# A tile scaled on ScalarE, gates split during the search, and experts with lists and transposes ahead

## The chip, the cores and the metric

One Trainium2 chip, and of it one core. The time is the device time of one execution of the whole program in microseconds (us). The kernel before takes 4244.7 us, the median of 3 runs (4243.14 to 4250.77).

## The reference

Two transformer layers on 16 sequences of 512 tokens, width 256. What matters here:

```python
# layer 0, for each of the 16 sequences
x1 = x + attn16x64(x) @ Wo          # 16 heads of 64, 4 key heads, rotary, distance bias, softmax
xn = layernorm(x); h = xn + mha16x16(rmsnorm(xn)) @ w_o     # a second attention, 16 heads of 16, causal
xf = rmsnorm(h)                                             # rows for the experts
# experts, for each sequence: top 2 of 8 experts a token; an expert keeps its 320 best tokens
logits = xf @ w_router; g, eidx = top_k(softmax(logits), 2)
vals, idx = top_k(masked_by_expert(g, eidx), 320)
y.at[tok].add((relu(xe @ w1[e]) @ w2[e]) * gate)
# layer 1: attention 16x16 and a token-shifted gated network
```

The kernel's own splitting and naming follow below. The expert stage gathers rows of `xf`, and adds its results to `x1` in DRAM.

## The kernel before, in words

The program has three stages with barriers between them: `layer0`, `experts` and `layer1`.

**Layer 0** works in frames of 128 beats, one frame per sequence and one more for the leftovers. Each engine has its own instruction stream, written out by hand: a loop over beats n with `f, r = n // 128, n % 128`, in which `if r ...` lines say what is issued in that beat. Engines run their streams in order and meet only through semaphores. Beats 0 to 63 of a frame compute the attention of 16 heads of 16, beats 64 to 127 (and the first beats of the next frame) that of the 16 heads of 64, called g. Its work comes in 32 pairs p: 8 groups of two heads and in each 4 query tiles qt = p % 4, of width 128, 256, 384 and 512 keys. For a pair and head i:

- PE makes the scores (`scores_g`, L683), DVE adds the bias and takes the maximum (`biased_max`, L989), ACT takes the exponential with its sum (`exponentials_g`, L1348), and DVE the reciprocal of both sums (`reciprocal_g`, L995).
- The probabilities are scaled by the reciprocal. `scaled_on_pool` says by whom: POOL (`scale`, L1526) has head 0 of all tiles and head 1 of tiles 2 and 3, DVE (L999) head 1 of tiles 0 and 1. `scaled` gives the semaphore and count that PE waits for.
- PE transposes the scaled tile (`turn_g`, L694), DVE copies head 0 out of PSUM (`copy_g`, L1008) and ACT head 1 (`copy_g`, L1358), and PE multiplies by the values (`values_g`, L711). A tile's transposes wait for the copy of the tile before it of the same head.

POOL also adds residuals, rotates queries and keys and takes a power for the next layer norm; ACT also copies projections.

In the last frame, from beat 98 on, a **search** finds per expert and sequence the gate of the 320th token, bit by bit: 15 rounds of two beats. In each DVE counts (`ask`, L1175), PE adds up over partitions (`add_up`, L842), and DVE keeps the bits (`keep_bits`). Four last steps (`choose_slots`, `add_up_last`, L847 to L853) turn it into slot numbers. `split_gates` (L1607 to L1613) writes each gate as three bf16 parts, on POOL, in beats 4 to 7 of the leftover frame. After PE's last transposes come 64 closing products with Wo (`fill_wo`, L752).

**The experts** run e = 0 to 7. DVE builds one-hot tables of slots in four quarters (`tables`, L223 to L229), in two buffers. PE multiplies them (`choose`, L263) to the list of an expert's tokens, ACT copies the list (L300), SP spreads it by DMA (L145), DVE makes indices (`indices`, L235 to L239), and POOL gathers the 320 rows by indirect DMA (`gather`, L167). PE transposes the rows (L273), ACT copies them (L314), PE makes the hidden layer (L284, Relu on ACT, L319) and the outputs (L290), ACT scales them by the gate (L326), and POOL adds them to DRAM (`scatter`, L180). On PE the order is: transposes of e, list of e + 1, hidden e, outputs e. SP loads the weights of expert e + 2 behind each list, and behind lists 3 and 4 the weights of layer 1. ACT also writes constant key rows for layer 1 (`key_rows`, L305).

Of the kernel before, what the change touches and what calls it, by code (L numbers as in the profile page):

```python
# [23 lines left out]
P = 128  # L24
B, T, D = 16, 512, 256
NT = T // P
# [23 lines left out]
def experts(nc, a, x1_d, xf_d, K, L):  # L50

    ctx = ExitStack()
    with ctx:
# [19 lines left out]
        KEPT = 6  # L73

# [18 lines left out]
        xeT = sb("xeT", [P, NC, CAP], F32)  # L93
# [7 lines left out]
        idx_ready, gather_out = sem("idx_ready"), sem("gather_out")  # L101
# [15 lines left out]
        with nc.Block() as block:  # L117
# [42 lines left out]
            def _(pool):  # L160

                def gather(e):
# [6 lines left out]
                    pool.sem_inc(gather_out, 1)  # L169
# [39 lines left out]
            def _(dve):  # L209
# [31 lines left out]
                tables(0, (0, 1, 2, 3))  # L241
# [12 lines left out]
            def _(pe):  # L254

                def choose(e):
                    if e >= E:
                        return
# [8 lines left out]
                choose(0)  # L267
                for e in range(E):
                    pe.wait_ge(gathered[e % 2], 48 * (e // 2 + 1))
                    for st in range(3):  # L270
# [4 lines left out]
                    choose(e + 1)  # L275
                    pe.wait_ge(xeT_copied, NC * (e + 1))
                    pe.wait_ge(weights[e], 32)
                    for f in range(FT):
                        if f == 1:
                            wait(pe, y_done, 3 * e)  # L280
                        if f == 3:
                            pe.wait_ge(h_done, FT * e + 1)
                        for c in range(NC):
                            m = nc.tensor.matmul(h_bank(f)[:, 0:CAP], w1[:, e % KEPT, c, f * P:(f + 1) * P], xeT[:, c, :], start=c == 0, stop=c == NC - 1)  # L284
                        m.then_inc(h_ready, 1)
                    for st in range(3):
                        q = sizes[st]
                        for f in range(FT):
                            pe.wait_ge(h_done, FT * e + (FT if st > 0 else max(f, 1 + st) + 1))
                            m = nc.tensor.matmul(y_bank(st)[0:q, 0:D], hT[:, f, st * P:st * P + q], w2[:, e % KEPT, f, :], start=f == 0, stop=f == FT - 1)  # L290
                        m.then_inc(y_ready, 1)

            @block.scalar
            def _(act):
# [11 lines left out]

                key_rows(0, 0)
                key_rows(0, 1)
                copy_table(0)
                key_rows(0, 2)  # L310
                for e in range(E):
                    act.wait_ge(xeT_ready, e + 1)
                    for c in range(NC):
# [2341 lines left out]
```

## Time and profile before

| | |
|---|---|
| median of 3 runs | 4244.7 us |
| profiled execution | 4247.6 us, span of its instructions 4245.9 us |
| mean granted PE clock | 0.98 of full |
| busy share of the span | PE 91%, DVE 71%, ACT 61%, POOL 57% |
| layer 0 | to about 2822 us of the span |
| experts | 2824 to 2973 us |
| layer 1 | from 2973 us |

Engines: PE is TensorE's matmul side and PEld its weight loads, DVE is VectorE, ACT is ScalarE, POOL is GpSimd, SP is the engine that issues most DMAs. A name such as L694 is a line of the kernel. A row's arrow (`<-`) with an engine and a line says what ended the idle time ahead of the instruction.

### The profile page before, as it was taken

To read this page: it belongs to the slowest core of one execution; us is meant where nothing else is said; L and a number is where in the kernel's file an instruction comes from. 1 tells how busy PE (TensorE), PEld (TensorE's weight loads), DVE (VectorE), ACT (ScalarE), POOL (GpSimd) and SP (SyncE) were. 2 spreads that over 40 slices of the span, in tenths; PEclk is the share of its full clock that TensorE was granted. 3 is DMA by queue.
4 is the path that set the end of the run, shared out by engine and by line. 5 is a ranking of instruction groups with operands and counts; after the bars stand their busy time and mean duration, and the time that the engine had idled before them with its cause. 6 is when DMAs were issued, how large, how long until landed. Compare 5 with 4: busy or idle time off the path is not lost. (4 is left out here: it accounts for less than half of the span.)

```text
span 4245.9 us, 105007 instructions
## 1 busy us (share of the span) xinstructions
PE 3878.1 (91%) x37020; PEld 2547.2 (60%) x37020; DVE 3016.7 (71%) x8878; ACT 2604.1 (61%) x6236; POOL 2399.8 (57%) x3856
## 2 busy tenths in 40 slices
PE   3999999999999999999999999868799999999998
PEld 1565656556556556565565566556566666666666
DVE  4676776767667767766777676773678778787776
ACT  2656556556566565565665655523577777777776
POOL 3657557566575565665765756436455555454452
PEclk8999999999999999999999999879899999999999
DMA  4323334243243333342432333214424324233230
GB/s 130 76 77 88 79 78 95 68 98 81 71 99 76 73 89 81 86 95 60 106 77 74 86 80 76 58 63 106 75 48 61 60 48 70 46 57 60 49 59 22
DMA packets 171255, 316.54 MB, mean 75 GB/s; under 512 B 24432, under 2 KB 114864, under 8 KB 165424
## 3 DMA queue, kind: packets, MB, share of 16 engines
q1 hardware_dynamic: 165616, 300.38, 33.1%
q0 software_dynamic: 3968, 5.25, 0.8%
q8 instruction: 301, 4.93, 0.5%
q10 hardware_dynamic: 1152, 4.19, 0.3%
q14 instruction: 218, 1.79, 0.2%
HBM read 126.38 MB, written 32.31 MB: 37 GB/s over the span
## 5 line engine op out<-in xcount | busy, mean ns | idle before, releaser
L1526 POOL TENSOR_SCALAR l_prob_wo<-l_prob_wo,l_recip_g 128x384 f32<-128x384 f32 (+3 forms) x768 | 927.6, 1218 | 296.2 <-DVE l_recip_g L995 292.2
L2082 DVE TENSOR_REDUCE l_neg_max<-l_bank 128x1 f32<-128x512 f32 x1024 | 680.8, 684 | 241.4 <-PE l_bank L1921 239.2
L2234 ACT ACTIVATE l_pts<-l_bank 128x512 f32<-128x512 f32 x1024 | 593.1, 596 | 296.7 <-PE l_bank L1936 287.8
L1348 ACT ACTIVATE l_prob_wo<-l_prob_wo,l_neg_max_g 128x128 f32<-128x128 f32 (+3 forms) x1024 | 571.1, 559 | 317.4 <-DVE l_neg_max_g L989 311.6
L976 DVE CUSTOM_DVE_ANT_0 l_bank<-l_bank,l_mask 128x128 f32<-128x128 f32 (+3 forms) x1024 | 501.1, 500 | 322.2 <-PE l_bank L632 314.1
L1340 ACT ACTIVATE l_pts<-l_bank 128x128 f32<-128x128 f32 (+3 forms) x1024 | 437.5, 436 | 420.4 <-PE l_bank L650 404.1
L989 DVE CUSTOM_DVE_ANT_0 l_prob_wo<-l_bank,l_bias 128x128 f32<-128x128 f32 (+3 forms) x1024 | 475.7, 483 | 275.4 <-PE l_bank L683 253.2
L694 PE MATMUL l_bank<-ident,l_prob_wo 128*128 128x128 f32 x2560 | 432.9, 285 | 80.4 <-POOL l_prob_wo L1526 35.0
L694 PEld LDWEIGHTS l_bank<-ident,l_prob_wo 128*128 128x128 f32 x2560 | 293.9, 143 | 313.4 <-issue 180.3
L1921 PE MATMUL l_bank<-next_ks,l_qs 96*128 96x512 bf16 x1024 | 393.1, 384 | 29.7 <-DVE l_neg_max L2082 22.9
L1936 PEld LDWEIGHTS l_bank<-l_qs,next_ks 128*128 128x128 bf16 x4096 | 303.6, 97 | 181.3 <-ACT l_pts L2234 30.6
L1936 PE MATMUL l_bank<-l_qs,next_ks 128*128 128x128 bf16 x4096 | 395.7, 219 | 0.9 <-ACT l_pts L2234 0.7
L683 PE MATMUL l_bank<-l_kT,l_qT 64*128 64x128 f32 (+3 forms) x2048 | 360.4, 466 | 20.9 <-DVE l_neg_max_g L989 17.8
L632 PE MATMUL l_bank<-l_ks,l_qs 96*128 96x128 bf16 (+3 forms) x1024 | 307.9, 306 | 50.1 <-DVE l_neg_max L976 49.8
L2324 POOL CAST next_max_parts<-l_neg_max 128x4 bf16<-128x4 f32 x256 | 71.2, 278 | 496.0 <-DVE l_neg_max L2082 496.0
L711 PE MATMUL l_bank<-l_pts,l_v 128*64 128x256 f32 (+1 forms) x3072 | 341.9, 359 | 2.5 <-ACT l_pts L1358 0.8
L725 PE MATMUL l_bank<-l_xnT,l_w 128*128 128x512 f32 x640 | 340.7, 615 | 0.7 <-ACT l_xnT L1395 0.7
L649 PE MATMUL l_bank<-l_qs,l_ks 128*128 128x128 bf16 x2560 | 310.3, 221 | 22.0 <-ACT l_pts L1340 20.8
L1514 POOL CAST l_max_parts<-l_neg_max 128x4 bf16<-128x4 f32 x256 | 49.5, 193 | 493.4 <-DVE l_neg_max L976 493.1
L649 PEld LDWEIGHTS l_bank<-l_qs,l_ks 128*128 128x128 bf16 x2560 | 197.5, 98 | 158.5 <-ACT l_pts L1340 61.8
L1358 ACT COPY l_pts<-l_bank 128x384 f32<-128x384 f32 (+3 forms) x531 | 218.6, 414 | 117.9 <-PE l_bank L694 115.5
L1950 PE MATMUL l_bank<-l_pts,next_vpad 128*32 128x128 f32 x8192 | 276.7, 275 | 3.9 <-ACT l_pts L2234 1.0
(278 smaller groups left out, 8081.3 us busy)
## 6 DMA issues: line engine op xcount, KB each, us to landing
l_bias<-bias SPq DMA_DIRECT2D x128, 512.0 KB, 4.5
l_qs<-parts SPq DMA_DIRECT2D x384, 64.0 KB
l_qs<-l_qs SPq DMA_DIRECT2D x90, 256.0 KB
l_x<-in_x SPq DMA_DIRECT2D x32, 512.0 KB, 4.7
l_kT<-l_bias SPq DMA_DIRECT2D x128, 128.0 KB, 3.3
l_qT<-l_arena SPq DMA_DIRECT2D x128, 128.0 KB, 3.1
l_qT<-l_bias SPq DMA_DIRECT2D x128, 128.0 KB, 3.0
l_prob_wo<-in_Wo SPq DMA_DIRECT2D x15, 1024.0 KB, 4.8
```

The source lines that it names most:

```text
L649: m = nc.tensor.matmul(to[:, j * P:(j + 1) * P], ks[:, h, j * P:(j + 1) * P], qs[:, h, qt * P:(qt + 1) * P], start=True, stop=j < qt)
L683: nc.tensor.matmul(G4[(v + i) % 4][:, 0:w], qT[half, g, qt * P:(qt + 1) * P], kT[half, g // 2, 0:w], start=True, stop=True).then_inc(s.g_s ...
L694: m = nc.tensor.transpose(PT[i][:, j * P:(j + 1) * P], prob[qt][:, i, j * P:(j + 1) * P], ident[:, :])
L976: nc.vector.tensor_tensor_reduce(S[u % 2][:, 0:w], S[u % 2][:, 0:w], mask[:, T - w:T], -1.0, 3.0e38, ALU.add, ALU.min, neg_max[:, k:k + 1] ...
L989: nc.vector.tensor_tensor_reduce(prob[qt][:, i, :], G4[v % 4][:, 0:w], bias[:, g % 2, i, T - w:T], -1.0 / ROOT, 3.0e38, ALU.add, ALU.min, ...
L1340: nc.scalar.activation(pts[:, q % 2, i, 0:w, :], TB[u % 2][:, 0:w * P].rearrange("p (j q) -> p j q", j=w), ACT.Exp, scale=DS ** -0.5).then ...
L1348: nc.scalar.activation(prob[qt][:, i, :], prob[qt][:, i, :], ACT.Exp, bias=neg_max_g[:, k:k + 1], scale=-1.0, accum_out=sums_g[:, k:k + 1] ...
L1526: nc.gpsimd.tensor_scalar(prob[qt][:, i, :], prob[qt][:, i, :], recip_g[:, k:k + 1], None, ALU.mult).then_inc(s.g_scaled, 1)
L1921: nc.tensor.matmul(S[n % SB][:, :], qs[b % 2][0:96, h, qt * P:(qt + 1) * P], ks[b % 2][0:96, h, :], start=True, stop=True).then_inc(s.scor ...
L1936: m = nc.tensor.matmul(TB[u % 2][:, j * P:(j + 1) * P], ks[b % 2][:, h, j * P:(j + 1) * P], qs[b % 2][:, h, qt * P:(qt + 1) * P], start=Tr ...
L2082: nc.vector.tensor_reduce(neg_max[:, n % (2 * UNITS):n % (2 * UNITS) + 1], S[n % SB][:, :], AX.X, ALU.max, negate=True).then_inc(s.max_rea ...
L2234: nc.scalar.activation(pts[:, q % 2, u % H, :, :], TB[u % 2][:, :].rearrange("p (j q) -> p j q", j=NT), ACT.Exp, scale=DS ** -0.5).then_in ...
```

## The change

It has four edits.

1. In g, the 512-wide tile of head 1 is no longer scaled by POOL but by ACT (`scale_wide`), at beat 68 + 2p, ahead of that beat's `copy_g`. POOL has five scalings a group instead of six.
2. `split_gates` goes from beats 4 to 7 of the leftover frame to beats 104, 110, 116 and 122 of the last frame, among the search rounds.
3. On PE, `add_up_last(1)` goes from beat 3 to beat 6 of the leftover frame, and `add_up_last(2)` from beat 5 to beat 8, behind the closing products of the first tile.
4. In the experts, PE's order is: hidden e, transposes of e + 1, a list (up to three ahead), outputs e. The transposes of expert 1 stay behind the outputs of 0. `xeT` has two buffers. POOL issues the gathers of experts 0 and 1 first and then that of e + 2 ahead of the scatter of e. DVE's tables follow a written order and no longer wait for `gather_out`.

```diff
+        LISTS_BEFORE_OUT = {0: 2, 1: 3, 2: 5, 3: 6, 4: 7}
+        LISTS_BEHIND_OUT = {1: 4}
+        TABLES_BEFORE = (((1, 0, 2),), ((1, 2, 4), (2, 0, 2)), ((2, 2, 4), (3, 0, 3)), ((3, 3, 4), (4, 0, 4)),
+                         ((5, 0, 4),), ((6, 0, 4),), ((7, 0, 4),), ())
-        xeT = sb("xeT", [P, NC, CAP], F32)
+        xeT = sb("xeT", [P, 2, NC, CAP], F32)
...
                 gather(0)
+                gather(1)
                 for e in range(E):
-                    if e + 1 < E:
-                        gather(e + 1)
+                    if e + 2 < E:
+                        gather(e + 2)
                     scatter(e)
...
                 for e in range(E):
-                    cut = 2 if e == 0 else 3
-                    if e + 1 < E:
-                        tables(e + 1, range(0, cut))
+                    for which, first, last in TABLES_BEFORE[e]:
+                        tables(which, range(first, last))
                     indices(e)
-                    if e + 1 < E:
-                        dve.wait_ge(gather_out, e + 1)
-                        tables(e + 1, range(cut, NT))
...
+                def turn_rows(e):
                     pe.wait_ge(gathered[e % 2], 48 * (e // 2 + 1))
+                    wait(pe, xeT_copied, NC * e)
...
+                def hidden(e):
                     pe.wait_ge(xeT_copied, NC * (e + 1))
                     pe.wait_ge(weights[e], 32)
                     for f in range(FT):
-                        if f == 1:
-                            wait(pe, y_done, 3 * e)
+                        if e > 0 and f in (1, 2):
+                            pe.wait_ge(y_done, 3 * (e - 1) + f)
...
+                choose(0)
+                choose(1)
+                turn_rows(0)
+                for e in range(E):
+                    hidden(e)
+                    if 0 < e < E - 1:
+                        turn_rows(e + 1)
+                    if e in LISTS_BEFORE_OUT:
+                        choose(LISTS_BEFORE_OUT[e])
+                    outputs(e)
+                    if e in LISTS_BEHIND_OUT:
+                        choose(LISTS_BEHIND_OUT[e])
+                    if e == 0:
+                        turn_rows(1)
...
                 key_rows(0, 2)
+                key_rows(0, 3)
+                key_rows(1, 0)
+                copy_table(1)
+                copy_rows(0)
                 for e in range(E):
...
+                    if 0 < e < E - 1:
+                        copy_rows(e + 1)
+                    if e in LISTS_BEFORE_OUT:
+                        copy_table(LISTS_BEFORE_OUT[e])
...
-                    if 0 < e < 6:
-                        key_rows(*divmod(e + 2, NT))
+                    if e in LISTS_BEHIND_OUT:
+                        copy_table(LISTS_BEHIND_OUT[e])
+                    if e == 0:
+                        copy_rows(1)
+                    if 1 < e < 5:
+                        key_rows(1, e - 1)
...
         def scaled_on_pool(p, i):
-            return i == 0 or p % NT > 1
+            return i == 0 or p % NT == 2
+
+        def scaled_on_scalar(p, i):
+            return i == 1 and p % NT == 3
...
-                    if 2 * ROUNDS < k < 2 * ROUNDS + 6 and k % 2:
-                        add_up_last((k - 2 * ROUNDS) // 2)
+                    if k == 2 * ROUNDS + 1:
+                        add_up_last(0)
...
+                        if f == B and r == 6:
+                            add_up_last(1)
                         if f == B and 8 <= r < 12:
                             for j in range(4):
                                 fill_wo(f - 1, r - 8, j, 1)
+                            if r == 8:
+                                add_up_last(2)
...
+                def scale_wide(b, p):
+                    act.wait_ge(s.g_recip, BEATS * b + p + 1)
+                    v = prob[p % NT][:, 1, :]
+                    nc.scalar.activation(v, v, ACT.Copy, scale=recip_g[:, 2 * p + 1:2 * p + 2]).then_inc(s.g_scaled_a, 1)
...
+                        if r >= 68 and r % 2 == 0 and scaled_on_scalar((r - 68) // 2, 1):
+                            scale_wide(f, (r - 68) // 2)
...
-                    if f == B and 4 <= r < 8:
-                        split_gates(r - 4)
+                    if f == B - 1 and r in (104, 110, 116, 122):
+                        split_gates((r - 104) // 6)
```

## Rows read from the trace of the kernel before

**Rows 1.** The page's part 1: busy us, share of the span, instructions of each engine.

```profile
PE 3878.1 (91%) x37020; PEld 2547.2 (60%) x37020; DVE 3016.7 (71%) x8878; ACT 2604.1 (61%) x6236; POOL 2399.8 (57%) x3856
```

**Rows 2.** Busy time by stretch: stretch, length, PE, PEld, DVE, ACT, POOL, clock, DMA share.

```profile
997.00:1088.00 91.00, 84.16 (x638) 53.70 (x635) 62.86 (x239) 64.13 (x198) 70.10 (x60) 1.00 0.41 88
...
2880.00:2900.00 20.00, 16.91 (x123) 13.24 (x120) 9.28 (x17) 6.24 (x12) 13.88 (x10) 0.83 0.66 162
```

**Rows 3.** Who waited for whom: us in total, times, longest, over the whole run.

```profile
PE l_bank L694 <- POOL l_prob_wo L1526: 35.0, 58, 1.1
...
PE moe_bank L273 <- DMA moe_xe<-xf,moe_idx_in: 20.6, 7, 11.1
```

**Rows 4.** PE in order of time in one frame's g half: start, us, instruction, [idle before].

```profile
1036.72 0.91 PE L694 MATMUL l_bank<-ident,l_prob_wo 128*128 128x128 f32 x5 [0.68 <-POOL l_prob_wo L1526]
...
1047.90 0.63 PE L694 MATMUL l_bank<-ident,l_prob_wo 128*128 128x128 f32 x2 [0.44 <-POOL l_prob_wo L1526]
...
1067.84 1.13 PE L683 MATMUL l_bank<-l_kT,l_qT 64*128 64x512 f32 x4 [0.98 <-DVE l_neg_max_g L989]
...
1077.28 0.55 PE L694 MATMUL l_bank<-ident,l_prob_wo 128*128 128x128 f32 x3 [1.10 <-POOL l_prob_wo L1526]
...
1091.32 0.66 PE L694 MATMUL l_bank<-ident,l_prob_wo 128*128 128x128 f32 x4 [0.22 <-POOL l_prob_wo L1526]
```

**Rows 5.** POOL in order of time, in that frame.

```profile
1033.56 4.58 POOL L1526 TENSOR_SCALAR l_prob_wo<-l_prob_wo,l_recip_g 128x512 f32<-128x512 f32 x4
...
1038.75 6.17 POOL L1526 TENSOR_SCALAR l_prob_wo<-l_prob_wo,l_recip_g 128x384 f32<-128x384 f32 x5 [0.61 <-DVE l_recip_g L995]
```

**Rows 6.** Groups of instructions by form: count, busy us, mean ns of one, idle before.

```profile
L1526 POOL TENSOR_SCALAR l_prob_wo<-l_prob_wo,l_recip_g 128x512 f32<-128x512 f32 x256 | 399.8, 1569 | 7.7 <-DVE l_recip_g L995 7.2
...
L1348 ACT ACTIVATE l_prob_wo<-l_prob_wo,l_neg_max_g 128x512 f32<-128x512 f32 x256 | 184.2, 720 | 80.5 <-DVE l_neg_max_g L989 77.7
...
L1411 ACT CAST parts<-l_arena 128x512 bf16<-128x512 f32 x58 | 35.3, 609 | 0.0
```

**Rows 7.** ACT and PE in order of time, groups 0 and 5 of that frame.

```profile
1009.56 0.35 ACT L1358 COPY l_pts<-l_bank 128x256 f32<-128x256 f32 x1
...
1010.14 0.82 PE L694 MATMUL l_bank<-ident,l_prob_wo 128*128 128x128 f32 x6
...
1064.19 0.36 ACT L1358 COPY l_pts<-l_bank 128x256 f32<-128x256 f32 x1
...
1064.69 0.52 PE L694 MATMUL l_bank<-ident,l_prob_wo 128*128 128x128 f32 x3
```

**Rows 8.** POOL and PE in order of time, end of layer 0.

```profile
2798.70 2.38 POOL L1607 CAST parts<-gate_of 128x512 bf16<-128x512 f32 x1
...
2799.72 0.59 PE L850 MATMUL l_bank<-l_ks,parts 128*128 128x1 f32 x2 [2.41 <-DVE l_ks L1198]
...
2807.84 14.05 PE L752 MATMUL l_bank<-l_qs,l_outT 128*128 128x256 f32 x64 [0.72 <-issue]
```

**Rows 9.** PE in order of time in the experts; last line: landing of gathers (L167).

```profile
2845.51 1.52 PE L273 MATMUL moe_bank<-ident,moe_xe 128*128 128x128 f32 x6 [11.13 <-DMA moe_xe<-xf,moe_idx_in]
...
2863.27 2.46 PE L263 MATMUL moe_bank<-moe_record,moe_is_high 128*20 128x80 bf16 x64
...
2865.66 4.57 PE L284 MATMUL moe_bank<-moe_xeT,moe_w 128*128 128x320 f32 x16
...
2870.07 5.49 PE L290 MATMUL moe_bank<-moe_w,moe_hT 128*128 128x256 f32 x24
...
2894.70 4.44 PE L263 MATMUL moe_bank<-moe_record,moe_is_high 128*20 128x80 bf16 x64
...
2954.02 4.57 PE L284 MATMUL moe_bank<-moe_xeT,moe_w 128*128 128x320 f32 x16 [0.84 <-ACT moe_xeT L314]
...
2958.43 5.49 PE L290 MATMUL moe_bank<-moe_w,moe_hT 128*128 128x256 f32 x24
...
DMA to landing us min/median/max: 2.5/3.4/6.6
```

More of the change, by code:

```diff
@@ L100, in experts @@
         weights = [sem(f"weights{e}") for e in range(E)]
-        idx_ready, gather_out = sem("idx_ready"), sem("gather_out")
+        idx_ready = sem("idx_ready")
         next_setup, next_loaded, next_rows = sem("next_setup"), sem("next_loaded"), sem("next_rows")
@@ L265, in choose @@
                     m.then_inc(picked, 1)
-                choose(0)
-                for e in range(E):
+                def turn_rows(e):
                     pe.wait_ge(gathered[e % 2], 48 * (e // 2 + 1))
+                    wait(pe, xeT_copied, NC * e)
                     for st in range(3):
@@ L283, in _, with outputs @@
                         for c in range(NC):
-                            m = nc.tensor.matmul(h_bank(f)[:, 0:CAP], w1[:, e % KEPT, c, f * P:(f + 1) * P], xeT[:, c, :], start=c == 0, stop=c == NC - 1)
+                            m = nc.tensor.matmul(h_bank(f)[:, 0:CAP], w1[:, e % KEPT, c, f * P:(f + 1) * P], xeT[:, e % 2, c, :], start=c == 0, stop=c == NC - 1)
                         m.then_inc(h_ready, 1)
+                def outputs(e):
                     for st in range(3):
                         q = sizes[st]
+                        if e > 0 and st == 2:
+                            pe.wait_ge(y_done, 3 * e)
                         for f in range(FT):
@@ L305, in key_rows, with copy_rows @@
                     nc.scalar.copy(L.ks[k][96:128, g * H:(g + 1) * H, :], L.ones_of[96:128, :].unsqueeze(2).to_broadcast([32, H, T])).then_inc(next_rows, 1)
+                def copy_rows(e):
+                    act.wait_ge(xeT_ready, e + 1)
+                    for c in range(NC):
+                        nc.scalar.copy(xeT[:, e % 2, c, :], bank[2 + c][:, 0:CAP]).then_inc(xeT_copied, 1)
                 key_rows(0, 0)
@@ L310, in _ @@
                 key_rows(0, 2)
+                key_rows(0, 3)
+                key_rows(1, 0)
+                copy_table(1)
+                copy_rows(0)
                 for e in range(E):
-                    act.wait_ge(xeT_ready, e + 1)
-                    for c in range(NC):
-                        nc.scalar.copy(xeT[:, c, :], bank[2 + c][:, 0:CAP]).then_inc(xeT_copied, 1)
-                    if e + 1 < E:
-                        copy_table(e + 1)
                     for f in range(FT):
@@ L484, in layer0 @@
             sem(n) for n in ("scores_ready", "max_ready", "split", "max_turned", "max_placed", "t_ready", "exp_ready", "pv_ready", "out_turned"))
-        s.g_scores, s.g_max, s.g_exp, s.g_recip, s.g_scaled, s.g_scaled_v, s.g_turned, s.g_copied_v, s.g_copied_a, s.g_pv, s.g_out = (
-            sem("g_" + n) for n in ("scores", "max", "exp", "recip", "scaled", "scaled_v", "turned", "copied_v", "copied_a", "pv", "out"))
+        s.g_scores, s.g_max, s.g_exp, s.g_recip, s.g_scaled, s.g_scaled_v, s.g_turned, s.g_copied_v, s.g_copied_a, s.g_pv, s.g_out, s.g_scaled_a = (
+            sem("g_" + n) for n in ("scores", "max", "exp", "recip", "scaled", "scaled_v", "turned", "copied_v", "copied_a", "pv", "out", "scaled_a"))
         s.w_ready = sem("w_ready")
@@ L517, in scaled @@
             if scaled_on_pool(p, i):
-                return s.g_scaled, 6 * (PAIRS * b + p // NT) + (1, 2, 3, 5)[qt] + i
+                return s.g_scaled, 5 * (PAIRS * b + p // NT) + (1, 2, 3, 5)[qt] + i
+            if scaled_on_scalar(p, i):
+                return s.g_scaled_a, PAIRS * b + p // NT + 1
             return s.g_scaled_v, 2 * (PAIRS * b + p // NT) + qt + 1
@@ L995, in reciprocal_g @@
                     nc.vector.reciprocal(recip_g[:, k:k + 2], sums_g[:, k:k + 2]).then_inc(s.g_recip, 1)
-                    if not scaled_on_pool(p, 1):
+                    if p % NT < 2:
                         dve.wait_ge(s.g_recip, BEATS * b + p + 1)
@@ L1458, in _ @@
                             exponentials_g(f - 1, 31, 1)
+                        if r == 2:
+                            scale_wide(f - 1, 31)
                         if r in (0, 2, 4, 6):
@@ L1650, in _ @@
                             residual(f, plan(f).residual.index(r))
-                    if there(f - 1) and r < 4:
+                    if there(f - 1) and r < 4 and scaled_on_pool((r + 60) // 2, r % 2):
                         scale(f - 1, (r + 60) // 2, r % 2)
```

6 lines of the change are left out of this document (1 added, 5 removed).

## The prediction, made before the changed kernel was run

> **What bounds the kernel.** I read the busy shares first. TensorE (PE) works 91% of the span, and no other engine over 71% [rows 1]. So a microsecond is won where PE idles or runs at its lower clock, and almost nowhere else. Three stretches are touched.
>
> The first is the second-head half of layer 0's frames. I call the 16 passes of layer 0 frames, one per sequence of the batch; one takes about 168 us, and its second half is 8 groups of 4 query tiles. In one such half PE is busy 84.16 of 91 us at full clock, ScalarE (ACT) 64.13 and GpSimd (POOL) 70.10 [rows 2]. PE's idle time ahead of the transposes of the probabilities is put down to POOL's scaling in 35.0 us over the run [rows 3]. One frame laid out in time shows these waits: 0.68, 0.44, 1.10 and 0.22 us ended by POOL, and 0.98 by the maxima of VectorE (DVE) [rows 4]. The other frames but the last run in the same order at nearly the same distances, so I take fifteen frames as fifteen times this one.
>
> The second is the end of layer 0, and the third the experts: of PE's waits for gathered rows 20.6 us in 7 [rows 3], and a clock share of 0.83 in the 20 us around the longest of the later ones [rows 2]. Layer 1 is not edited.
>
> **Part 1, the widest second-head tile on ScalarE.** Removed: 128 POOL scalings of 128x512 at 1.57 us. Added: 128 ACT instructions of the same size. No row shows a scaling from SBUF to SBUF in float32 on ACT; its neighbours are the cast of 128x512, 0.61 us, and the exponential with two vector operands, 0.72 [rows 6]. I take 0.65, as the next instruction overlaps about 0.1.
>
> What goes: POOL is in order, so the wide tile of head 2 stood behind that of head 1, and tile 0 of the next group behind both. In the group at 1033 us four scalings run without a pause for 4.58 us [rows 5], and PE gets the wide tile 0.68 us late [rows 4]. ACT instead scales it right after the next group's first two exponentials, some 4 us before PE asks. So the 0.68 and the 0.22 (the last group's) go. The 0.44 is tile 0 of the next group, which ends POOL's run of five scalings, among them the wide ones [rows 5]; it goes too. The 1.10 is a 384-wide tile held up by the next frame's power on POOL, and stays. Relief: 0.68 + 0.44 + 0.22 = 1.34 us a frame, 20.1 us over fifteen.
>
> What comes: on ACT the new instruction stands in front of the copy of tile 1's transposes, for which PE waits before the 384-wide transposes. In two of the eight groups that copy starts with no idle time ahead: in group 0 it ends at 1009.91, and PE takes up the dependent transposes halfway into its run at 1010.14 [rows 7], so 0.65 us meets about 0.5 us of slack; in group 5 it ends at 1064.55 and PE goes on at 1064.69 [rows 7], so 0.5 us comes out behind. But group 5 is followed by the 0.98 us wait for DVE [rows 4], which is itself blocked on the load of x and does not move, so that is swallowed. Elsewhere ACT idles ahead of the copy or PE comes later. Cost: 0.2 to 0.3 us a frame, 4.5 us in all. ACT carries 8 x 0.65 = 5.2 us a frame more, which fits in 27 us of idle time, but in places that I haven't followed; for these I keep 3.6 us back. Bounds of this part: -20.1 (all relief, nothing paid), and on the other side full price in all groups, 8 x 0.65 x 15 = 78 us, less 20.1. The row nearest to the case is the slack in group 0, so I take **-12**.
>
> Once this is gone, the next late ones are PE's own loops over ACT and DVE, which start from PE and move with it.
>
> The Trainium skill (Perfetto Trace Analysis, Optimizing Scalar/DVE Operations) says that GpSimd and VectorE share an SBUF read port that a two-port VectorE operation locks; by that, 1.57 us less POOL work a group also frees VectorE, and the relief would be nearer to its full 20 us than to my 12. No row here isolates it.
>
> **Part 2, the end of layer 0.** In the last frame the search on DVE sets the pace; eight more ACT instructions there and the four gate splits in POOL's idle time between its scalings I cost at nothing, within 2 us either way. The splits (2.38 us the first, about 7 in all) ran behind the last scaling beside PE's closing work [rows 8], where nothing waited for them: gain nothing. What does gain is the order on PE. The search's second sum stood in front of transposes and products that were ready, and PE idled 2.41 us [rows 8]; now they go first. The slot transposes go behind the first eight of the 64 closing products, 14.05 us [rows 8], and DVE's slot work still ends inside these. Bounds 0 and -3; I take **-2**.
>
> **Part 3, the experts.** PE runs from 2845.51 to 2958.43 + 5.49 = 2963.92, 118.4 us. Per expert at full clock, from start to start: transposes about 0.85 (the first took 1.52 at the lower clock), choice of the next list 2.39, hidden layer 4.41, and outputs 5.49 [rows 9]. The new order changes this:
> - waits for gathered rows after the first: 20.6 - 11.1 = 9.5 us [rows 3]. Lists come one to three experts earlier. Following POOL through its gathers and scatters, each gather is issued 4 to 12 us before PE asks: -9.5.
> - the half-clock stretch behind the fourth expert's wait: the choice took 4.44 for 2.46 [rows 9], and its transposes lose 0.6 in proportion. The clock fell where PE had idled; without the wait I expect it whole: -2.6.
> - the second list's choice moves into the first wait of 11 us: -4.4, as it ran at the low clock. But the hidden layer of expert 0 then starts at about 2847.9, while the clock is still low, +1.9, and its row copy is no longer covered, +0.8.
> - row copies: the last expert's 0.84 [rows 9] goes, as its transposes are ahead of the outputs; the second expert's, whose transposes now stand behind the outputs, comes: 0.
>
> New waits cost nothing that I can find: the next transposes wait for the row copies of the expert before (made two stages earlier), hidden tiles 1 and 2 for output copies that end under hidden tile 0, and behind ScalarE's key-row copy, about 1.9 us, the first Relu comes late but still before the fourth hidden tile needs its bank (3.3 us in). DVE's wait on `gather_out`, which goes, let it pass at once. DVE has room for the lists (9.28 of 20 us busy [rows 2]).
>
> Sum -9.5 - 2.6 - 4.4 + 1.9 + 0.8 = -13.8. Against it: the fourth expert's gather now meets the weights and the next layer's loads in the DMA queues. Gathers took 2.5 to 6.6 us to land [rows 9]; I charge the middle of that surplus, 1.5: **-12.3**. Bounds: -14, and -8 if that wait is whole and the clock falls again (3.1 + 2.6 back). The first gather, and the tail from PE's end to layer 1, hang on chains that are not shortened.
>
> The Trainium skill (DMA: Bandwidth & Descriptors, Issuing engines are not separate DMA queues) has all DMAs run on the same 16 engines and interleave, so POOL's gathers do not get past SP's loads; by that the charge would be the full 3.1 us, and the part -10.7.
>
> **Sum.** -12 - 2 - 12.3 = -26.3. The profiled execution took 4247.6 us (span 4245.9), so 4221.3; its own time lies 2.9 above the median of the runs, 4244.7. From the median that is 4218.4; I say **4220**, 0.6% faster.
>
> **Rivals.**
> - *A: another wait steps in, in layer 0.* PE reaches the next late tile earlier and waits there, as with the 384-wide tile that POOL gave late by 1.10 [rows 4]. For it: that tile's chain runs through POOL as before. Against: the three waits are in other groups. Part 1 gives 0: 4244.7 - 14.3 = 4230. Chance 0.2.
> - *B: lists ahead gain little,* since gathers and scatters on POOL (13.88 of 20 us busy [rows 2]) or the queues pace the experts. Part 3 gives -5: 4245 - 19 = 4226. Chance 0.12.
> - *C, slower: ScalarE's order.* The scaling delays the copy behind it in every group without idle time, at 0.65 us each. With five of eight groups at full price: 5 x 0.65 x 15 = 49, less 20.1 and 14.3, +14: 4259. It decides above 3.5 groups a frame at full price, (20.1 + 14.3) / 15 / 0.65. For it: ACT's copies have zero idle time ahead in groups 0 and 5 [rows 7]. Against: the slack counted above. Chance 0.07.
> - *D: more than forecast,* the full 20 us in layer 0 and DVE freed: 4208. Chance 0.08.
> - *E: the parts cancel,* within noise of 4244.7. Chance 0.04.
>
> Forecast 0.49. Its own range is 4212 to 4229. About 0.2% (8.5 us) is what a measurement of this kernel can tell from no change, so "faster" is below 4236. Forecast, A, B and D are mostly under that: 0.82; same 0.11; slower 0.07. For 8 times in 10 the range takes in A, B and D but not C and E: 4205 to 4236.
>
> **What would show it.** In the frames, the POOL waits in groups 2, 3 to 4 and 7 gone, a frame shorter by about 0.8 us, the 1.10 still there; if C, waits of PE for ACT's copies grow in groups 0 and 5. At the end of layer 0, no 2.4 us gap before the search's second sum. In the experts, about 105 us from first transposes to last output, and the clock whole after expert 0; if B, waits for gathered rows stay. I am wrong if frame time does not fall, or if the experts lose under 8 us.

## The result, and the profile after

The changed kernel takes 4212.9 us (median of 4 runs, 4210.1 to 4219.1), the kernel before 4247.7 beside it (4 runs, 4243.1 to 4253.1): ratio 0.9919, 95% interval 0.9907 to 0.9932, so 29 to 40 us or 0.8% faster. Forecast 4220, range 4205 to 4236.

I cut both traces at the same instructions (starts of the second-head halves, end of the closing products, first expert transposes, last output):

| stretch | before, us | after, us | change | forecast |
|---|---|---|---|---|
| start to frame 0's second-head half | 154.2 | 155.7 | +1.5 | 0 |
| 15 frames, from there to frame 15's | 2516.7 | 2498.0 | -18.8 | -12 |
| last half frame, to the end of the closing products | 151.0 | 145.8 | -5.2 | -2 |
| on to the first expert transposes | 23.6 | 23.6 | 0 | 0 |
| experts, to the last output | 118.4 | 105.6 | -12.8 | -12.3 |
| last output to layer 1, and layer 1 | 1281.9 | 1283.9 | +2.0 | 0 |

The first and the last stretch are not edited: over fourteen traces they take 153.1 to 155.7 and 1281.5 to 1283.9 us, so their changes are scatter.

The page's first part of the changed kernel, beside [rows 1]:

```profile
PE 3874.0 (92%) x37020; PEld 2543.6 (60%) x37020; DVE 3004.5 (71%) x8878; ACT 2669.7 (63%) x6364; POOL 2207.9 (52%) x3728
```

The same half frame as a window, and then the experts around the fourth one's gather, beside [rows 2] (length, PE, PEld, DVE, ACT, POOL, clock, DMA share, GB/s):

```profile
991.00:1082.00 91.00, 85.08 (x642) 54.30 (x641) 62.15 (x239) 69.16 (x208) 59.61 (x53) 1.00 0.43 88
2853.00:2873.00 20.00, 19.02 (x188) 14.29 (x187) 19.03 (x38) 6.22 (x14) 17.08 (x11) 1.00 1.04 325
```

POOL lost 10.5 us of work in the half frame, ACT gained 5, and PE works 0.9 us more of 91. In the experts PE works 19.02 of 20 us at full clock, where it had 16.91 at 0.83. Line numbers moved with the edit: transposes L694 are now L729, scores L683 are L718, and POOL's scaling L1526 is L1574. PE's waits over the whole run (us, times, longest), against [rows 3]:

```profile
PE l_bank L729 <- ACT l_pts L1402: 27.5, 54, 1.5
...
PE l_bank L729 <- POOL l_prob_wo L1574: 24.2, 34, 1.1
...
PE l_bank L718 <- DVE l_neg_max_g L1028: 9.3, 14, 1.6
...
PE moe_bank L271 <- DMA moe_xe<-xf,moe_idx_in: 2.1, 2, 1.1
```

The waits for POOL fell by 10.8 us, those for DVE's maxima by 8.5 (17.8 before), those for ACT's copies rose by 9.4 (18.1 before). The share put down to POOL is not to be read by itself. Where POOL's scaling and DVE's copy end almost together, a trace names now one, now the other: kernel e8 below, whose layer 0 is that of the changed kernel, has 35.6 us for POOL and 13.9 for DVE's copies. The sum of the two is steady: 60.6 before, 49.4 changed, 49.5 in e8, so some 11 us less.

The frame of [rows 4], PE's waits in its second-head half:

```profile
1010.18 0.30 PE L729 MATMUL l_bank<-ident,l_prob_wo 128*128 128x128 f32 x1 [0.44 <-DVE l_pts L1047]
...
1031.99 0.63 PE L729 MATMUL l_bank<-ident,l_prob_wo 128*128 128x128 f32 x2 [0.44 <-POOL l_prob_wo L1574]
...
1042.14 0.63 PE L729 MATMUL l_bank<-ident,l_prob_wo 128*128 128x128 f32 x2 [0.44 <-DVE l_pts L1047]
...
1059.45 0.52 PE L729 MATMUL l_bank<-ident,l_prob_wo 128*128 128x128 f32 x3 [0.64 <-ACT l_pts L1402]
...
1062.02 1.13 PE L718 MATMUL l_bank<-l_kT,l_qT 64*128 64x512 f32 x4 [0.40 <-DVE l_neg_max_g L1028]
...
1071.46 0.55 PE L729 MATMUL l_bank<-ident,l_prob_wo 128*128 128x128 f32 x3 [1.10 <-POOL l_prob_wo L1574]
```

The 0.68, ahead of a 512-wide tile, has gone, and so has the 0.22. Behind the 0.68 stood another wait, 0.51 ahead of the next group's 256-wide tile (tile 1); it is now 0.44. The 0.44 of [rows 4] also stands ahead of a 256-wide tile, and it stayed. It was not POOL's backlog: POOL had been idle for 1.91 us when it began that tile, released by DVE's reciprocal. PE's 0.51 and POOL's line, both of before:

```profile
1038.14 0.30 PE L694 MATMUL l_bank<-ident,l_prob_wo 128*128 128x128 f32 x1 [0.51 <-ACT l_pts L1358]
...
1046.83 1.08 POOL L1526 TENSOR_SCALAR l_prob_wo<-l_prob_wo,l_recip_g 128x256 f32<-128x256 f32 x1 [1.91 <-DVE l_recip_g L995]
```

A later wait of 0.86, put down to DVE's copy, is now 0.72. The 0.98 is split into 0.64 for the new scaling's delay and 0.40. The 1.10 is untouched.

The wait for DVE in group 5 did not stand still. DVE is held there by the load of x, and SP issues that load right behind a load of `bias` that waits for DVE's maxima of group 5. So the load moves with the frame. The issue of the load and DVE's first use of it, before and then changed (the half frame starts at 993.93 and at 988.91):

```profile
1061.76 0.43 SPq L1794 DMA_DIRECT2D l_x<-in_x  x1
...
1067.03 0.43 DVE L1099 BATCH_NORM_STATS2 l_stats<-l_x 128x6 f32<-128x256 f32 x1 [3.39 <-DMA l_x<-in_x]
```

```profile
1055.91 0.43 SPq L1842 DMA_DIRECT2D l_x<-in_x  x1
...
1061.21 0.43 DVE L1138 BATCH_NORM_STATS2 l_stats<-l_x 128x6 f32<-128x256 f32 x1 [3.42 <-DMA l_x<-in_x]
```

From the start of the half frame the load is issued at 67.8 and then at 67.0, and DVE takes it up at 73.1 and then at 72.3. PE comes past this point 0.8 us earlier, which is most of the 1.1 us that the frame won.

ACT in time in group 5, and then its scalings as one group by form (count, busy us, mean ns):

```profile
1058.34 0.71 ACT L1393 ACTIVATE l_prob_wo<-l_prob_wo,l_recip_g 128x512 f32<-128x512 f32 x1
1058.95 0.36 ACT L1402 COPY l_pts<-l_bank 128x256 f32<-128x256 f32 x1
```

```profile
L1393 ACT ACTIVATE l_prob_wo<-l_prob_wo,l_recip_g 128x512 f32<-128x512 f32 x128 | 91.1, 712 | 0.5 <-DVE l_recip_g L1034 0.5
```

The end of layer 0 on PE, beside [rows 8]. L882 to L885 are the search's last sums, L888 the slot transposes, now inside the closing products:

```profile
2775.90 0.59 PE L882 MATMUL l_bank<-parts 128*128 128x1 f32 x2
2776.34 0.56 PE L883 MATMUL l_bank<-l_ks,parts 128*128 128x1 f32 x2
2776.77 2.09 PE L729 MATMUL l_bank<-ident,l_prob_wo 128*128 128x128 f32 x8
2778.79 1.55 PE L746 MATMUL l_bank<-l_pts,l_v 128*64 128x256 f32 x8
2780.27 1.43 PE L729 MATMUL l_bank<-ident,l_prob_wo 128*128 128x128 f32 x8
2781.54 0.28 PE L885 MATMUL l_bank<-l_ks,parts 128*128 128x1 f32 x2
...
2784.97 3.69 PE L787 MATMUL l_bank<-l_qs,l_outT 128*128 128x256 f32 x16 [0.72 <-issue]
2788.50 0.60 PE L888 MATMUL l_bank<-ident,l_ks 128*128 128x128 f32 x4
2788.94 10.53 PE L787 MATMUL l_bank<-l_qs,l_outT 128*128 128x256 f32 x48
```

And the experts on PE, beside [rows 9]: the first hidden layer at the low clock, the second copy uncovered, the one gather that is still late, then no idle time to the end.

```profile
2825.40 6.23 PE L283 MATMUL moe_bank<-moe_xeT,moe_w 128*128 128x320 f32 x16 [0.84 <-ACT moe_xeT L328]
...
2841.25 4.58 PE L283 MATMUL moe_bank<-moe_xeT,moe_w 128*128 128x320 f32 x16 [0.84 <-ACT moe_xeT L328]
...
2862.31 0.92 PE L271 MATMUL moe_bank<-ident,moe_xe 128*128 128x128 f32 x6 [0.98 <-DMA moe_xe<-xf,moe_idx_in]
...
2923.18 5.49 PE L293 MATMUL moe_bank<-moe_w,moe_hT 128*128 128x256 f32 x24
```

### The profile page after: what moved, and what is told of

It reads as the page before. It is cut to its first block and busy times, and to the rows that moved or that the text cites. A ratio compares the mean times of both kernels' runs of the same rounds, so it can differ in the third digit from the quotient of the medians.

```text
span 4212.6 us, 105013 instructions
## 1 busy us (share of the span) xinstructions
PE 3874.0 (92%) x37020; PEld 2543.6 (60%) x37020; DVE 3004.5 (71%) x8878; ACT 2669.7 (63%) x6364; POOL 2207.9 (52%) x3728
## 5 line engine op out<-in xcount | busy, mean ns | idle before, releaser
L1574 POOL TENSOR_SCALAR l_prob_wo<-l_prob_wo,l_recip_g 128x384 f32<-128x384 f32 (+3 forms) x640 | 735.1, 1157 | 441.1 <-DVE l_recip_g L1034 437.0
L729 PE MATMUL l_bank<-ident,l_prob_wo 128*128 128x128 f32 x2560 | 429.1, 283 | 78.8 <-ACT l_pts L1402 27.5
L729 PEld LDWEIGHTS l_bank<-ident,l_prob_wo 128*128 128x128 f32 x2560 | 292.9, 142 | 306.5 <-issue 220.2
L718 PE MATMUL l_bank<-l_kT,l_qT 64*128 64x128 f32 (+3 forms) x2048 | 358.5, 464 | 12.4 <-DVE l_neg_max_g L1028 9.3
L746 PEld LDWEIGHTS l_bank<-l_pts,l_v 128*64 128x64 f32 x3072 | 202.9, 138 | 116.1 <-issue 28.1
```

The lines of the kernel that those rows point to most:

```text
L729: m = nc.tensor.transpose(PT[i][:, j * P:(j + 1) * P], prob[qt][:, i, j * P:(j + 1) * P], ident[:, :])
L746: m = nc.tensor.matmul(OT[64 * i:64 * (i + 1), 2 * P * k + skip:2 * P * (k + 1)], v0[:, j, g // 2, :], pts_g[:, k, i, j, skip:2 * P], star ...
L1574: nc.gpsimd.tensor_scalar(prob[qt][:, i, :], prob[qt][:, i, :], recip_g[:, k:k + 1], None, ALU.mult).then_inc(s.g_scaled, 1)
```

## The experiments

Theory 1 is what the prediction and the result suggest: three parts that add, a scaling on ScalarE that is nearly free, and an end of layer 0 that was won by PE's order. Rivals stand with each run. The kernels were timed in three groups (e1 to e4, e5 to e8, e9 to e12), each beside the kernel before (4249.8, 4244.2 and 4253.7 us), and the ratios are to that. "Frame" is the median of the 15 periods of layer 0 in the trace: 167.81 before, 166.41 changed.

| kernel | median us | ratio, 95% interval | frame us |
|---|---|---|---|
| e1 wide only | 4229.8 | 0.9950 (0.9938 to 0.9962) | 166.43 |
| e2 experts only | 4237.5 | 0.9966 (0.9954 to 0.9979) | 167.75 |
| e3 end only | 4241.2 | 0.9978 (0.9969 to 0.9988) | 167.78 |
| e4 wide unscaled | 4209.4 | 0.9902 (0.9888 to 0.9916) | 166.35 |
| e5 two passes | 4247.7 | 1.0005 (0.9996 to 1.0013) | 168.35 |
| e6 scaling behind copy | 4210.9 | 0.9924 (0.9908 to 0.9939) | 166.32 |
| e7 power later | 4205.5 | 0.9905 (0.9892 to 0.9918) | 165.71 |
| e8 transposes behind | 4215.6 | 0.9927 (0.9914 to 0.9939) | 166.29 |
| e9 splits back | 4210.6 | 0.9905 (0.9888 to 0.9922) | 166.45 |
| e10 power later, copy first | 4193.2 | 0.9859 (0.9839 to 0.9879) | 165.18 |
| e11 order back | 4216.0 | 0.9917 (0.9901 to 0.9932) | 166.49 |
| e12 changed again | 4215.6 | 0.9918 (0.9902 to 0.9933) | 166.47 |

**One part at a time.** e1, e2 and e3 are the kernel before with one part each: e1 has the wide scaling on ACT (edit 1), e2 the experts' new order (edit 4), and e3 the end of layer 0 (edits 2 and 3). The three edits together make the changed kernel.

> The kernel before with edit 1 alone (widest second-head tile on ScalarE in all 16 frames). Theory 1 (the three waits behind GpSimd in the trace of before are what was won, and the last frame's 5 us came from the search's order on PE): the 15 frames lose 18.8 us as in the changed kernel, the last frame 0 to 2, total 19 to 21 us faster. Rival 1 (the last frame's gain is also the scaling's): 23 to 25 us faster, and in the trace the 2.41 us wait in front of the search's second sum stays while the frame is still 4 us shorter or more. Rival 2 (the frames' gain needed another part of the change): the frames lose less than 15.

> The kernel before with the experts' edit alone. Theory: the experts take 105 to 106 us instead of 118.4 and the kernel is 12 to 13 us faster; frames as before. Rival (the experts' gain depends on what the edits of layer 0 leave behind, such as the clock at their start or a gate split that is done earlier): under 10 us faster, with a longer first stretch.

> The kernel before with the end of layer 0 alone: the search's last sums and slot transposes behind ready PE work, gate splits among the search rounds; wide tiles still on GpSimd. Theory 1 (this edit gave most of the 5.2 us of the last frame): 3 to 5 us faster. Rival 1 (the scaling gave most of it): 1 to 2.5 us faster. Third way (splits now stand in front of GpSimd's late scalings and cost): 0 to 3 us slower, with PE waits for GpSimd in the last frame's second half.

e1 is 21 us faster (16 to 26), by the trace 18.3: 17.3 in the 15 frames, 0.3 in the last half frame. Rival 1 falls by the trace; its 23 to 25 us lie inside the interval. e2 is 14 us faster (9 to 19), 10.2 by the trace in the experts, 108.2 us and not 105 to 106: two gathers come 1.58 and 1.19 us late there. e3 is 9 us faster (5 to 13), 6.4 by the trace, more than its theory had. The three trace differences, 18.3, 9.3 and 6.4 of the span, make 34.0, and the changed kernel's is 33.3. That they meet so closely is in part chance: the traces of e2 and e3 each hold one frame that is over 5 us longer than the rest. The timings make 44 us (30 to 58) against 34 (29 to 40). So nothing shows that the parts help or hinder each other, to within some 10 us.

But e2, whose layer 0 is that of before, has a last half frame 3.4 us shorter than before. So I cut that stretch at the search's first closing sum. Ahead of that cut no kernel's search order on PE differs, and the traces take 119.0 to 126.0 us there (e5, with its second pass, 128.8), with clocks of 0.83 to 0.90 (e5: 0.81). Behind it, to the end of the closing products, those with the old order take 26.8 (before), 28.7 (e1), 26.9 (e2) and 26.5 (e11); the ten with the new order 22.3 to 23.8. That is the edit's own gain: 3.2 us between the kernel before and the changed one, 2.9 between e11 and the changed kernel again, 4.7 between e2 and e3. The rest of the 5.2 lies ahead of the cut, 124.2 to 122.2, where the edit does nothing.

**Order and splits apart.** e9 and e11 undo one half each of that part.

```diff
-                    if f == B - 1 and r in (104, 110, 116, 122):
-                        split_gates((r - 104) // 6)
+                    if f == B and 4 <= r < 8:
+                        split_gates(r - 4)                      (e9)
...
-                    if k == 2 * ROUNDS + 1:
-                        add_up_last(0)
+                    if 2 * ROUNDS < k < 2 * ROUNDS + 6 and k % 2:
+                        add_up_last((k - 2 * ROUNDS) // 2)
...
-                        if f == B and r == 6:
-                            add_up_last(1)
...
-                            if r == 8:
-                                add_up_last(2)                  (e11)
```

> The changed kernel with the four gate splits back behind the last scaling, the search's new order on PE kept. Theory 1 (the splits gained nothing where they stood, as the prediction says; the whole of the last frame's gain is PE's order): the same as the changed kernel within 1.5 us; last turn to end of the closing products and on to the experts as there. Rival (the splits, run beside the closing work, had delayed the list tables or the last scalings): 2 to 3 us slower than the changed kernel.

> The changed kernel with the search's last two sums and the slot transposes back in front of PE's ready work, the splits kept early. Theory 1 (a gap of 2.4 to 2.9 us in front of the second sum, and behind it some 5 us of PE work at half clock that the gap brings on): 4 to 5 us slower than the changed kernel, the last frame's four 128-wide transposes at 1.1 us instead of 0.66. Rival (only the gap counts, as the prediction had it): 2 to 3 us slower, and the clock behind the gap is whole.

e9's stretch behind the cut takes 23.2 us and its span 4211.9, like the 23.6 and 4211.7 of e12, the changed kernel again: the splits gained nothing. Its median is 5 us lower than e12's, with overlapping intervals; whether the early splits cost something stays open. e11's timing, 4216.0 against 4215.6, doesn't tell 3 us apart; its trace shows the gap back, and the stretch 2.9 us longer, where theory 1 had 4 to 5 and the rival 2 to 3:

```profile
2779.15 1.31 PE L729 MATMUL l_bank<-ident,l_prob_wo 128*128 128x128 f32 x5
2782.50 0.58 PE L885 MATMUL l_bank<-l_ks,parts 128*128 128x1 f32 x2 [2.04 <-DVE l_ks L1233]
...
2785.24 1.12 PE L729 MATMUL l_bank<-ident,l_prob_wo 128*128 128x128 f32 x4
```

Four transposes take 1.12 us there, half clock. But five took 1.31 already ahead of the gap, so here the gap did not bring the clock down, nor did it in the kernel before, which also had 1.31. In e2 it did: five take 0.74, then comes a gap of 2.89, and behind it four take 1.12.

```profile
2795.73 0.74 PE L724 MATMUL l_bank<-ident,l_prob_wo 128*128 128x128 f32 x5
2799.36 0.58 PE L880 MATMUL l_bank<-l_ks,parts 128*128 128x1 f32 x2 [2.89 <-DVE l_ks L1228]
...
2802.10 1.12 PE L724 MATMUL l_bank<-ident,l_prob_wo 128*128 128x128 f32 x4
```

e3, with no such gap, came to this place at full clock and stayed there: four take 0.66, and the clock behind the cut is 1.00, against 0.87 in e2. Where the clock was low at the cut, it is 0.84 with the gap (before, e11) and 0.89 without (changed, e12). So a gap costs itself and some clock behind it, most where the clock was whole: 2.9 us in one pair and 4.7 in the other.

**What ScalarE pays.** e4 leaves the wide scaling out, e5 adds a second pass over the scaled tile.

```diff
-                return s.g_scaled_a, PAIRS * b + p // NT + 1
+                return s.g_exp, UNITS * b + 2 * p + 2          (e4; no scale_wide)
...
                     nc.scalar.activation(v, v, ACT.Copy, scale=...).then_inc(s.g_scaled_a, 1)
+                    act.wait_ge(s.g_scaled_a, 2 * (PAIRS * b + p // NT) + 1)
+                    nc.scalar.activation(v, v, ACT.Copy).then_inc(s.g_scaled_a, 1)   (e5)
```

> The changed kernel with the scaling of the widest second-head tile left out altogether (PE waits for the exponential instead; the output of those rows is not normalised). It has the whole relief of GpSimd and none of ScalarE's cost. Theory 1 (ScalarE's scaling costs almost nothing, which is why the part gave 18.8 and not 12): 0 to 2 us faster than the changed kernel, so about 35 to 37 us faster than before. Rival (my charge of 4.5 to 8 us for ScalarE was right and the relief was bigger than 20.1): 5 to 9 us faster than the changed kernel, 40 to 44 faster than before.

> The changed kernel with a second pass of ScalarE over the scaled wide tile (a copy onto itself, 128x512, some 0.7 us, eight a frame), so ScalarE's cost of the edit is doubled and a little more. Theory 1 (ScalarE has room: leaving the scaling out won about 0.1 us a frame by the trace): 1 to 5 us slower than the changed kernel, with longer PE waits for ScalarE's copies in one or two groups a frame. Rival C of the prediction (each group without idle time pays in full): 5 of 8 groups at 0.7 us in 15 frames, some 50 us slower.

e4's median frame is 0.06 to 0.12 us shorter than in the two traces of the changed kernel, 1 to 2 us in 15 frames. Kernels with one and the same layer 0 differ by as much (166.29 in e8, 166.49 in e11), so the cost is between nothing and about 2 us by the trace. The timing points the other way: e4 is 42 us faster than before (36 to 48), inside the rival's 40 to 44 and only at the edge of theory 1's 35 to 37. Against the changed kernel's 34 (29 to 40) that is not decided. I go by the trace, and call the scaling's cost small, not measured. e5 went against my theory: 35 us slower than the changed kernel, where I had 1 to 5 and rival C 50. Its PE waits:

```profile
1015.91 0.52 PE L729 MATMUL l_bank<-ident,l_prob_wo 128*128 128x128 f32 x3 [0.71 <-ACT l_pts L1404]
...
1038.35 0.52 PE L729 MATMUL l_bank<-ident,l_prob_wo 128*128 128x128 f32 x3 [0.43 <-ACT l_pts L1404]
...
1071.49 0.52 PE L729 MATMUL l_bank<-ident,l_prob_wo 128*128 128x128 f32 x3 [1.29 <-ACT l_pts L1404]
```

The first 0.7 us at each place cost 0.1 us a frame, the next 0.7 cost 1.9. These places lie in groups 0, 2 and 5: there the first pass used up the slack. In e5's traced frame the load of x is issued at 68.8 us, not at 67.0, so the delay is passed on to it.

**The waits that are left.** e6 issues the wide scaling behind the copy, e7 the next frame's power behind a 384-wide scaling, e10 both.

```diff
-                        if r >= 68 and r % 2 == 0 and scaled_on_scalar((r - 68) // 2, 1):
-                            scale_wide(f, (r - 68) // 2)
                         if r >= 72 and r % 2 == 0:
...
                             copy_g(f, (r - 72) // 2)
+                        if r >= 68 and r % 2 == 0 and scaled_on_scalar((r - 68) // 2, 1):
+                            scale_wide(f, (r - 68) // 2)       (e6, e10)
...
-                    if there(c + 1) and r == 121:
+                    if not there(f) and there(c + 1) and r == 121:
                         power(c + 1)
...
                                 scale(f, (r - 68) // 2, r % 2)
+                        if there(c + 1) and r == 121:
+                            power(c + 1)                       (e7, e10)
```

> The changed kernel with ScalarE's wide scaling issued behind the copy of tile 1's transposes instead of in front of it. Theory 1 (the 0.64 us PE wait for that copy in group 5 is the edit's own cost, and is swallowed by the wait for VectorE behind it): the wait goes to 0.2 or less and the one behind it grows back to about 0.98; the frame changes by under 0.1 us, the kernel by 0 to 2 us. Rival (the order costs more than that one place): 3 us faster or more. Third way (the wide tile now comes late to PE): PE waits for ScalarE's scaling, 2 us slower or more.

> The changed kernel with the next frame's power on GpSimd issued behind the scaling of the second 384-wide tile of group 6 instead of in front of it. Theory 1 (the 1.10 us wait is made by the power standing in front): the wait falls to 0.3 us or less, a frame gets 0.5 to 1.0 us shorter, the kernel 8 to 15 us faster than the changed one. Rival (rival A's mechanism: what is late next is VectorE's or ScalarE's own chain, which starts from PE): the wait goes, the frame gets under 0.2 us shorter, the kernel is the same within 3 us.

> The changed kernel with both later experiments on it: the power behind the scaling of group 6's second 384-wide tile, and ScalarE's wide scaling behind the copy. Theory 1 (waits before group 6 are all in front of VectorE's wait for the load of x, so the copy's order wins nothing, and power wins its 0.7 us a frame): 7 to 10 us faster than the changed kernel, like the power alone within 2 us. Rival (the two add, and the copy's order wins 2 us as its one timing suggests): 10 to 12 us faster.

e6: the 0.64 is gone and the wait for DVE is back at 1.10, nothing won in this frame, as expected; the timing is that of the changed kernel. e7: the 1.10 is gone, the frame 0.70 shorter, 9 us in the 15 frames and 7 in the medians, just under theory 1's 8 to 15; theory 1 holds. Its place is taken by a 0.48 us wait for ACT's copy. e10 takes that too, and is 22 us faster than e12 beside it, where I had 7 to 10 and the rival 10 to 12: both missed. Waits of e7, and then of e10, around that place:

```profile
1055.57 0.52 PE L729 MATMUL l_bank<-ident,l_prob_wo 128*128 128x128 f32 x3 [0.64 <-ACT l_pts L1402]
...
1058.08 1.13 PE L718 MATMUL l_bank<-l_kT,l_qT 64*128 64x512 f32 x4 [0.35 <-DVE l_neg_max_g L1028]
...
1066.89 0.52 PE L729 MATMUL l_bank<-ident,l_prob_wo 128*128 128x128 f32 x3 [0.48 <-ACT l_pts L1402]
```

```profile
1054.62 1.13 PE L718 MATMUL l_bank<-l_kT,l_qT 64*128 64x512 f32 x4 [1.16 <-DVE l_neg_max_g L1028]
...
1062.44 0.90 PE L729 MATMUL l_bank<-ident,l_prob_wo 128*128 128x128 f32 x6 [0.16 <-DVE l_pts L1047]
...
1068.19 0.44 PE L729 MATMUL l_bank<-ident,l_prob_wo 128*128 128x128 f32 x2 [0.73 <-DVE l_pts L1047]
```

POOL's power and ACT's scaling made PE late at one point in group 6, one behind the other, so each alone wins less than both. That explains the 1.0 to 1.2 us that this frame won over e12 and the changed kernel. Three frames in which the load of x lands late (the second, eighth and thirteenth: 167.5 to 167.9 us in e12, 165.1 to 165.6 here) won 2.3 to 2.5. In them DVE takes up the load at 73.1 to 73.5 us in e12 and at 72.2 to 72.4 in e10, from an issue at 66.9 in both. In e6, with the copy first alone, it is 72.2 to 72.7, so the earlier landing comes with the copy's order; why is open.

**Where the experts' gain sits.**

```diff
-                    if 0 < e < E - 1:
-                        turn_rows(e + 1)
...
-                    if e == 0:
-                        turn_rows(1)
+                    if e < E - 1:
+                        turn_rows(e + 1)        (e8; ScalarE's copy_rows likewise)
```

> The changed kernel with the experts' lists ahead as there, but the next expert's transposes and row copies always behind the outputs instead of in front of them. Theory 1 (the experts' gain is the waits and the clock, which the lists ahead win; the place of the transposes only decides whether a row copy of 0.84 us is covered): six experts pay 0.84 us each, the experts take 110 to 111 us instead of 105.6, and the kernel is 5 us slower than the changed one. Rival (transposes in front also keep the clock up): 112 us or more, with half-clock stretches behind the uncovered copies.

The experts take 110.5 us, with eight uncovered copies of 0.84 and the clock whole behind expert 0: theory 1. The lists ahead win about 8 us. The transposes in front win six of these copies, 5 us, and PE then comes to the late gathers sooner: against the changed kernel's two traces (105.6 and 107.5) the stretch is 3 to 5 us longer. The timing doesn't show it: e8's median lies 2.7 us above the changed kernel's, and equals e12's.

**The changed kernel again.**

> The changed kernel once more, as a control for the others of this call and for the length of single frames. Theory (single frames fall to the lower clock between the second-head half and the next frame at random, some 5 us each, and the last frame's length moves by 3 us with its clock): the median frame is again 166.4 us, at most two of fifteen are over 170; the last frame takes between 142 and 149 us to the end of the closing products. Rival (the traces differ by more than that, so the frame's 1.3 us is chance): a median frame off by more than 0.3 us.

e12's median frame is 166.47, none over 170, last half frame 145.4: the theory. The experts take 107.5 us, with gather waits of 1.41 and 1.28 where the first trace had 0.98 once. Over the ten traces with the changed kernel's order of the experts that stretch runs from 105.3 to 108.2, and late gathers cost PE 0.4 to 2.8 us in it. With the old order it takes 118.4, 117.5 (e1) and 116.9 (e3).

## Why the prediction was right, and where it missed

The time lies 7 us below the forecast, between it and rival D's 4208. The places were right and the sum was near; two steps of part 1 were wrong and one term of part 2 was too small, so that the number is in part luck.

- **Part 1, -12 against -18.8.** Relief less cost stood at 1.34 - 0.3 us a frame, less 3.6 us for places not followed. This frame won 1.1 (167.62 to 166.51), the mean of 15 is 1.25, so fifteen times this one was 2 us low. The scaling took 0.71, not 0.65, and cost next to nothing by the trace, not 4.5 + 3.6.
- **Part 1, first step that failed: the 0.44.** It was read as the end of POOL's run of five scalings. It stands ahead of a 256-wide tile that POOL began after 1.91 us of idle time, and it stayed, in e4 too, where no one does the wide scaling. The relief was made up otherwise: 0.68 and 0.22 as forecast, 0.07 and 0.14 from two waits that weren't counted (0.51 to 0.44, 0.86 to 0.72), in all 1.11 for 1.34.
- **Part 1, second step that failed: "does not move".** A wait for a fixed load swallows what is lost ahead of it, but it would as well swallow what is won ahead of it, the 0.68 and the 0.44. The prediction used only the first half. The gain came through because the load is itself behind DVE's maxima on SP, and moved by 0.8 us. The swallowing of the new cost came as described, 0.98 to 0.64 + 0.40, and e6 confirms it.
- **Rival A** did happen in part (ACT's copies +9.4 us) but only where another wait stood behind. **Rival C** was nearer than its chance of 0.07 says: one more instruction of that size brings back 35 us.
- **DVE freed** by the shared port (the Trainium skill, Perfetto Trace Analysis, Optimizing Scalar/DVE Operations). A little of it is in the traces: the 128-wide scalings on DVE took 549 ns before and 566 after, the 256-wide 380 and 353, in all 118.8 and 117.7 us. Another group, which scales the rows for the experts, took 565 ns and then 487 (below), and e1, with edit 1 alone, has 487 too. DVE's busy time fell by 10.2 us in e1. On PE at most the 0.07 and 0.14 us of the traced frame can be its work, as the other waits that went were ended by POOL. No run parts it from the rest.

```profile
L1130 DVE SCALAR_TENSOR_TENSOR l_xn<-l_xn,l_rms,l_g2b 128x256 f32<-128x256 f32 x64 | 35.9, 565 | 25.4 <-POOL xp L1561 25.1 <-POOL l_rms L1648 0.3
```

```profile
L1169 DVE SCALAR_TENSOR_TENSOR l_xn<-l_xn,l_rms,l_g2b 128x256 f32<-128x256 f32 x64 | 30.9, 487 | 25.5 <-POOL xp L1609 25.5
```

- **Part 2, -2 against -2.9 to -4.7: the term was too small,** and the bound of -3 fails in two pairs of traces, e2 with e3 (4.7) and before with changed (3.2). I priced the gap and not the lower clock behind it, though I did so in part 3. The splits gained nothing, as forecast (e9). The other 2.0 of the last half frame's 5.2 us lie ahead of the cut, where the change does nothing.
- **Part 3, -12.3 against -12.8** in the first trace, -10.2 to -13 over all, against the one trace of before; measured from e1 or e3 it would be 0.9 to 1.5 us less. Each term came: gather waits 9.5 to 0.98, the choice at half clock 4.44 to 2.46, first hidden layer 6.23 (1.8 longer, forecast 1.9), two copies of 0.84. The charge of 1.5 for the gather's collision was 0.98 there, and 0.4 to 2.8 over ten traces, 2.7 of it in two waits in e12. The prediction's other estimate, from the Trainium skill (DMA: Bandwidth & Descriptors, Issuing engines are not separate DMA queues), was 3.1, more than any trace has; the DMA share of 1.04 in that window agrees with the crowding that the page describes. Rival B falls.

## What to carry to other kernels

Before work is moved to an engine with idle time, list the places where that engine stands with no idle time ahead, with the slack behind each: here 0.7 us a group was nearly free and 1.4 was not. Before a wait for a load is taken as fixed, look at what the load's issue waits for: if it is fixed, it swallows gains ahead of it as well as losses. A gap of 2 to 3 us on PE is to be priced with the clock behind it. When a wait is caused by two engines at one point, try both moves together, since each alone shows only part of the gain.

## What the hardware showed

Single frames of layer 0 are now and then some 5 us longer: 3 of 210 in 14 traces (173.3 in e2, 173.6 in e3 and 171.7 us in e4). All three are among the six frames with the longest wait for DVE's maxima in group 5 (1.96 to 2.42 us), while DVE waits for x. In e3's frame, behind a wait of 1.96 us (length, PE, PEld, DVE, ACT, POOL, clock):

```profile
390.00:396.00 6.00, 4.99 (x38) 2.98 (x36) 1.35 (x8) 3.69 (x13) 5.31 (x4) 1.00 0.86 250
396.00:402.00 6.00, 4.94 (x22) 3.96 (x22) 5.68 (x21) 3.46 (x9) 1.78 (x2) 0.65 0.05 18
402.00:408.00 6.00, 6.00 (x32) 4.20 (x33) 0.74 (x7) 2.00 (x7) 1.25 (x1) 0.50 0.00 0
408.00:414.00 6.00, 4.86 (x36) 3.16 (x36) 3.27 (x19) 3.78 (x12) 5.13 (x4) 0.99 0.01 3
```

The clock falls to half (1.2 GHz), stays there while PE is busy all six microseconds, and returns. Of the three other frames, those with waits of 2.03 and 2.29 us kept the full clock and cost little beside the wait; the one with 2.19 lost the clock for a shorter time, and the frame took 168.9 us, 2.5 over the median. So one frame can add 5 us to a run with no cause in the code, and of edits worth under 5 us the trace of the stretch tells more than the time.
